# A token mixer, a norm, a router and gates placed inside an edge sort, and list building moved behind a convolution

### Which function is being tuned?

```python
# stage 0, a mixer over the pairs (i, k)
a = pair_repr @ Wa + ba
b = pair_repr @ Wb + bb
g = jax.nn.sigmoid(pair_repr @ Wg + bg)
ab = jnp.einsum('bijk,bikl->bijl', a, b)
return g * ab @ Wo + bo
# stage 1, a mixture of 8 experts, the best two of each token
rw, re = jax.lax.top_k(jax.nn.softmax(logits, axis=-1), TOP_K)
out = tokens
for e in range(E):
    h = jax.nn.gelu(tokens @ w1[e] + b1[e], approximate=False)
    out = out + combine[:, e:e + 1] * (h @ w2[e] + b2[e])
# stage 3, gates of four experts out of graph attention over 262,144 random edges
e = jax.nn.leaky_relu(a_src[src] + a_dst[dst], negative_slope=0.2)
ee = jnp.exp(e - jax.ops.segment_max(e, dst, num_segments=M)[dst])
denom = jax.ops.segment_sum(ee, dst, num_segments=M)
agg = jax.ops.segment_sum(h[src] * (ee / (denom[dst] + 1e-16))[:, :, None], dst, num_segments=M)
```

### Which lines change?

It has these parts.

- SP loads the edges ahead of x. VectorE's small constants (`spread_out`, `flip`) are made before its wait for the edges. The reciprocal of the first norm is done at step (4, 3) of the sort, its scalings at (5, 4) and (5, 1).
- `l0_tensor` and `l0_scalar` stand behind `l0_first`, before the sort's own part on PE and ScalarE. They use banks 4 to 7. The biases bb and bo are added by a matmul of one row of ones; ScalarE adds ba and copies b. VectorE's sixteen products (`l0_product`) stand at steps 44 to 51 and 60 to 67.
- The add to x, the norm of stage 1 and its router become twelve units (`l0_units`), two for each k from 12 to 17, on VectorE at bits 6 and 2, on PE and ScalarE before every fourth half. The router's results share bank 4.
- The gates of stage 1 are made at step (18, 6); their exponentials on ScalarE stand behind its part of the sort.
- `below` gets a buffer of its own. `block_turn` is taken out, so the 128 block gathers wait only for the counting; `image_zero(2)` stands before them.
- `ends_vector` moves from the FFN of stage 1 to group 10 of the second convolution, `starts_tensor` to 11, `places_vector` to 13. `list_fields`, `list_lasts` and `list_joins` move into `graph_vector`, behind "s3_tok". SP's transfer for `prev_dst` goes behind the four of the tables.

```diff
+PRODUCTS = (44, 60)
+ENDS_AT, STARTS_AT, PLACES_AT = 10, 11, 13
...
-            below = sb("below", [P, 8, 2048], BF16, r)
+            sb("below_iota", [P, 8192], F32, r)
...
+        with region() as r:
+            below = sb("below", [P, 8, 2048], BF16, r)
...
+        def router_at(st, E, h):
+
+            return bank[4][:, h * TPB * E:(h + 1) * TPB * E] if st == 1 else bank[4 + h][:, 0:TPB * E]
...
-                if i == 3:
+                if i == 3 and st != 1:
...
-                    gate_exp(a, st, 1)
+                    if st != 1:
+                        gate_exp(a, st, 1)
...
-            gate_vector(v, link, st)
+            if st != 1:
+                gate_vector(v, link, st)
...
-                if s == 7 * NS and meanwhile is not None:
-                    meanwhile()
...
-            pe.wait_ge(S("spread_out"), 1)
...
+            pe.wait_ge(S("spread_out"), 1)
...
+            bb = W[0, "bb"][0:1].unsqueeze(1).broadcast_to([1, 8, C])
+            pe.wait_ge(S("s0_a"), 16)
...
+                    nc.tensor.matmul(bank[4 + g % 2][C:P, :].rearrange("p (i l) -> p i l", l=C), ones_f[0:1, 0:C], bb, start=True, stop=False)
...
-                pe.wait_ge(S("s0_a"), 16)
...
+        def rows_out(pe, n):
             gl = g_l[:, :].rearrange("l (h f) -> l h f", f=P)
...
+            if n == 0:
+                pe.wait_ge(S("s0_gab"), 16)
+            else:
+                pe.wait_ge(S("s0_out"), n)
+            nc.tensor.matmul(bank[5][:, :].rearrange("p (h w) -> p h w", w=C), ones_f[0:1, :], W[0, "bo"][0:1].unsqueeze(1).broadcast_to([1, 8, C]),
+                             start=True, stop=False)
+            for h in range(8):
+                m = nc.tensor.matmul(bank[5][:, h * C:(h + 1) * C], gl[:, 8 * n + h, :], W[0, "Wo"], start=False, stop=(h == 7))
+            m.then_inc(S("s0_out_t"), 1)
+
+        def l0_units(k):
+
+            if k == 12:
+                return (-1, 0)
+            return (2 * (k - 13) + 1, 2 * (k - 13) + 2)
+
+        def unit_tensor(pe, u):
+            if u + 1 < 8:
+                rows_out(pe, u + 1)
+            if u >= 0:
+                tail_tensor(pe, 1, u)
+
+        def unit_scalar(a, u):
+            if u >= 0:
+                tail_scalar(a, 1, u)
+
+        def unit_vector(v, u):
+            n = u + 1
+            if n < 8:
+                v.wait_ge(S("s0_out_t"), n + 1)
+                v.tensor_tensor(x_pair[:, group(n)], bank[5][:, :], x_pair[:, group(n)], ALU.add).then_inc(S("s0_out"), 1)
+            if u >= 0:
+                tail_vector(v, 1, u)
+            if u == 10:
+                v.sem_inc(done(0)[0], 1)
...
-                nc.scalar.activation(g_l[:, j * 512:(j + 1) * 512], bank[4 + (j + 2) % 4][0:C, :], ACT.Sigmoid, bias=W[0, "bg"]).then_inc(S("s0_g"), 1)
+                nc.scalar.activation(g_l[:, j * 512:(j + 1) * 512], bank[4 + (j + 2) % 4][0:C, :], ACT.Sigmoid, bias=W[0, "bg"])
+                nc.scalar.activation(a_k[:, j * 512:(j + 1) * 512], bank[4 + (j + 2) % 4][C:P, :], ACT.Identity, bias=W[0, "ba"][C:P]).then_inc(S("s0_a"), 1)
+            for g in range(16):
+                c0 = (g % 8) * 8
+                a.wait_ge(S("s0_b_t"), g + 1)
+                if g >= 8:
+                    a.wait_ge(S("s0_ab_t"), g - 7)
+                nc.scalar.copy(b_h[:, c0:c0 + 8, :], bank[4 + g % 2][C:P, :].rearrange("p (i l) -> p i l", l=C)).then_inc(S("s0_b"), 1)
             a.wait_ge(S("sort_zeroed"), ZEROED)
...
-            v.wait_ge(*weights_in(0))
...
-            link(v.tensor_tensor(x, x, W[0, "bo"].unsqueeze(1).broadcast_to([P, IMG, IMG]), ALU.add))
...
-                v.wait_ge(S("s0_g"), j + 1)
-                v.tensor_scalar(a_k[:, j * 512:(j + 1) * 512], bank[4 + (j + 2) % 4][C:P, :], W[0, "ba"][C:P], None, ALU.add).then_inc(S("s0_a"), 1)
+
+        def l0_product(v, g):
...
+            c0 = (g % 8) * 8
+            if g == 0:
+                v.wait_ge(S("s0_a"), 16)
+            v.wait_ge(S("s0_ab_t"), g + 1)
+            dst = gl[:, g // 8, :, c0:c0 + 8]
+            v.tensor_tensor(dst, dst, bank[6 + g % 2][0:C, :].rearrange("l (c j) -> l j c", j=C), ALU.mult).then_inc(S("s0_gab"), 1)
...
-            pe.wait_ge(S("y_ready"), at(1, "y_ready") + 8)
...
-            prod16 = a_dst_e[:, 0:NT * GE, :].rearrange("p (t g) h -> p t (g h)", g=GE)
+            prod16 = a_dst_e[:, EPP // 2:EPP // 2 + NT * GE, :].rearrange("p (t g) h -> p t (g h)", g=GE)
...
             v.sem_inc(S("s3_tok"), 1)
+            list_fields(v, link)
+            list_lasts(v, link)
+            list_joins(v, link)
             v.wait_ge(S("s3_prev_dst"), 16)
             link(v.tensor_tensor(join[:, 0:1], dst_f[:, 0:1], prev_dst[:, 0:1], ALU.is_equal))
             v.sem_inc(S("s3_joined"), 1)
...
-            sp.wait_ge(S("s3_last_dst"), 1)
-            sp.dma_start(prev_dst[1:P, :], last_dst[0:P - 1, :]).then_inc(S("s3_prev_dst"), 16)
...
                 sp.dma_start(adst_v[b], a_dst[:, :, :].rearrange("p (t b) f -> p t b f", b=B)[:, :, b, :]).then_inc(S("s3_tables"), 16)
+            sp.wait_ge(S("s3_last_dst"), 1)
+            sp.dma_start(prev_dst[1:P, :], last_dst[0:P - 1, :]).then_inc(S("s3_prev_dst"), 16)
...
+            g.wait_ge(*done(0))
+            image_zero(g, 2)
...
             for n in range(NB):
-                block_turn(g, n)
                 g.indirect_dma_start(out=blocks[:, n, :], out_offset=None, in_=sorted_d[:, :], in_offset=at(found_i[:, n:n + 1])).then_inc(S("block_in"), 16)
-            g.wait_ge(*done(0))
-            image_zero(g, 2)
...
-        def block_turn(g, n):
-
-            if n < 8:
-                if n:
-                    g.wait_ge(S("s0_a"), 2 * n)
-            elif n < 40:
-                half, step = divmod(n - 8, 16)
-                g.wait_ge(S("s0_b") if step < 8 else S("s0_gab"), 8 * half + step % 8 + 1)
-            elif n < 64:
-                g.wait_ge(S("s0_out"), (n - 40) // 3 + 1)
-            elif n < 88:
-                g.wait_ge(S("chan"), at(1, "chan") + (n - 64) // 3 + 1)
-            else:
-                g.wait_ge(S("scaled"), at(1, "scaled") + (n - 88) // 2 * 2 + 2)
...
                 if kind == "half":
+                    if n % 4 == 0 and n:
+                        for u in l0_units(11 + n // 4):
+                            unit_tensor(pe, u)
...
             for n in range(2 * TURNS):
+                if n % 4 == 0 and n:
+                    for u in l0_units(11 + n // 4):
+                        unit_scalar(a, u)
...
                 nc.scalar.copy(lanes(keys[:, 1 - HALF_IN[n], :], lane), lanes(psum[:, 0:EPP], lane)).then_inc(S("sort_lanes"), 1)
+            for h in range(2):
+                gate_exp(a, 1, h)
...
+            v.wait_ge(S("c_ready"), READY)
+            link(v.tensor_copy(spread_out[:, :, :].rearrange("p t (b c) -> p t b c", b=2),
...
+            v.sem_inc(S("spread_out"), 1)
+            link(v.tensor_copy(flip_i, iota_p))
...
             v.wait_ge(S("sort_edges"), 16)
...
-            v.wait_ge(S("c_ready"), READY)
...
-                if kind == "step" and k == 8 and bit == 7:
-                    v.wait_ge(S("std"), 8)
-                    v.reciprocal(rstd0[:, :, :], rstd0[:, :, :]).then_inc(S("rstd"), 8)
-                if kind == "step" and k in (10, 11) and bit == k - 1:
-                    for n in range(4 * (k - 10), 4 * (k - 10) + 4):
-                        ln_scale(v, 0, n)
+                if kind == "step":
+                    taken += 1
+                    if (k, bit) == (4, 3):
+                        v.wait_ge(S("std"), 8)
+                        v.reciprocal(rstd0[:, :, :], rstd0[:, :, :]).then_inc(S("rstd"), 8)
+                    if (k, bit) in ((5, 4), (5, 1)):
+                        for n in range(4 if bit == 1 else 0, 8 if bit == 1 else 4):
+                            ln_scale(v, 0, n)
+                    for first, at_step in ((0, PRODUCTS[0]), (8, PRODUCTS[1])):
+                        if at_step <= taken < at_step + 8:
+                            l0_product(v, first + taken - at_step)
+                    if 12 <= k < 18 and bit in (6, 2):
+                        unit_vector(v, l0_units(k)[int(bit == 2)])
+                    if (k, bit) == (18, 6):
+                        gate_vector(v, link, 1)
...
 
+            edges_sync(sp)
             sp.dma_start(x_pair[:, :], d["x"].rearrange("b c h w -> (b c) (h w)")).then_inc(S("x_in"), 16)
-            edges_sync(sp)
...
+            def beside_tensor(pe, g):
+                if g == STARTS_AT:
+                    starts_tensor(pe)
+                if g >= 8 and g % 2 == 0:
+                    table_tensor(pe, g // 2 - 4)
+
             l0_first(pe)
+            l0_tensor(pe)
             sort_tensor(pe)
+            pe.wait_ge(S("subs_read"), 8)
...
-                if st == 0:
-                    l0_tensor(pe)
...
-                    starts_tensor(pe)
...
             l0_first_scalar(a)
+            l0_scalar(a)
...
```

(12 more changed lines are left out.)

75 lines of the change are left out of this document (12 added, 63 removed).

### Where does the old version spend its time?

How to read it: one execution, slowest core, us unless ns; L and a number is a source line. 1 busy time by engine, 2 the same in 40 slices (tenths; PEclk the granted TensorE clock), 3 DMA queues, 4 the chain that set the end, 5 groups by cost and what they waited for, 6 DMA issues and landing times.

```text
span 2776.1 us, 20290 instructions
## 1 busy us (share of the span) xinstructions
PE 1389.2 (50%) x6502; PEld 642.8 (23%) x6502; DVE 1478.5 (53%) x2323; ACT 647.3 (23%) x1138; POOL 815.6 (29%) x870
## 2 busy tenths in 40 slices
PE   1022111798969750000000000248987999979889
PEld 0021111585224210000000000114444222224432
DVE  7999999635566404111111111587325655566566
ACT  1010000104621450010010100124014666630043
POOL 2000000255410578777777776700000000000000
PEclk8555555557979775555555555559988999989989
DMA  9920000000000841111111111301000000000000
GB/s 227 204 61 0 0 0 15 4 10 15 9 22 1 55 151 15 17 17 20 17 19 17 17 19 16 131 1 24 0 1 4 1 1 1 1 7 0 0 0 31
DMA packets 69686, 79.72 MB, mean 29 GB/s; under 512 B 43472, under 2 KB 61536, under 8 KB 67040
## 3 DMA queue, kind: packets, MB, share of 16 engines
q1 hardware_dynamic: 38976, 60.51, 10.0%
q0 software_dynamic: 26016, 9.69, 3.4%
q10 hardware_dynamic: 4608, 8.39, 0.9%
HBM read 30.03 MB, written 48.50 MB: 28 GB/s over the span
## 4 chain that ended last, share of the span: by engine, by line
PE 37%; DVE 27%; POOL 18%; issue 9%; DMA 2%; ACT 1%; POOLq 0%; DVEq 0%; ACTq 0%; SPq 0%
POOL rows L2007 13%; DVE keys L2277 11%; PE bank L1032 9%; PE bank L547 7%; PE bank L584 7%; PE bank L487 2%; PE bank L455 2%; POOL keys L2013 2%; POOL scratch_start L1987 2%; DMA rows<-scratch_row,idx_ring 2%; DVE x_pair L1542 2%; PE bank L569 2%; PE bank L1175 1%; PE bank L1184 1%; POOL rows L1995 1%
## 5 line engine op out<-in xcount | busy, mean ns | idle before, releaser
L2007 POOL DMA_INDIRECT rows<-scratch_row,idx_ring x512 | 501.8, 980 | 162.9 <-issue 158.3
L1603 PE MATMUL bank<-ident,last 128*20 128x128 f32 x3 | 0.8, 402 | 742.9 <-DVEq L1840 742.9
L2277 DVE TENSOR_TENSOR keys<-keys 128x1024 f32<-128x1024 f32 (+1 forms) x388 | 353.4, 952 | 7.5
L793 DVE TENSOR_TENSOR hid<-hid,bank 128x512 f32<-128x512 f32 (+1 forms) x256 | 232.2, 949 | 185.8 <-PE bank L569 184.6
L2141 POOL DMA_INDIRECT keys<-scratch_sorted,weights_odd x128 | 125.2, 978 | 605.0 <-DVEq L2330 499.7
L1799 DVE TENSOR_TENSOR z<-rows,a_dst_e 128x64 f32<-128x64 f32 x34 | 10.0, 293 | 508.1 <-DMA rows<-scratch_row,idx_ring 508.1
L648 ACT ACTIVATE hid<-bank,weights_odd 128x512 f32<-128x512 f32 x384 | 240.9, 684 | 153.1 <-PE bank L547 151.8
L547 PE MATMUL bank<-wide,weights_odd 64*128 64x512 f32 x768 | 227.7, 672 | 14.4 <-ACT hid L648 14.3
L584 PE MATMUL bank<-hid,weights_odd 128*64 128x512 f32 x768 | 208.6, 624 | 0.5 <-DVE hid L793 0.5
L1032 PE MATMUL bank<-wide,weights_even 128*128 128x512 f32 x416 | 186.8, 604 | 9.2 <-DVE x_pair L1097 8.4
L1603 PEld LDWEIGHTS bank<-ident,last 128*20 128x20 f32 x3 | 0.3, 108 | 743.8 <-issue 743.7
(11 more groups left out here) (432 smaller groups left out, 2380.7 us busy)
## 6 DMA issues: line engine op xcount, KB each, us to landing
scratch_sums<-wide SPq DMA_DIRECT2D x12, 2048.0 KB, 72.6
rows<-scratch_row,idx_ring POOLq DMA_INDIRECT x544, 2.4
scratch_y<-keys ACTq DMA_DIRECT2D x32, 256.0 KB, 2.4
scratch_sums<-sums_out SPq DMA_DIRECT2D x34, 192.0 KB, 1.9
y_low<-scratch_y SPq DMA_DIRECT2D x6, 1024.0 KB, 6.3
scratch_start<-wide SPq DMA_DIRECT2D x2, 2048.0 KB, 16.8
a_dst_e<-scratch_start SPq DMA_DIRECT2D x1, 4096.0 KB, 14.6
keys<-scratch_sorted,weights_odd POOLq DMA_INDIRECT x136, 2.7
```

The lines of the kernel that those rows point to most:

```text
L793: v.tensor_tensor(blocks, blocks, bank[4 + b][:, :].unsqueeze(1).broadcast_to([P, KS, 512]), ALU.mult).then_inc(S("scaled"), 1)
L2007: g.indirect_dma_start(out=rows[:, b, c, :], out_offset=None, in_=row_d[:, :], in_offset=at(idx_ring[:, b, c:c + 1])).then_inc(s_gath[b], 16)
L2277: m = v.tensor_tensor(o, p, q, op)
```

### What were the times without the change?

| | us |
|---|---|
| runs of the kernel before, three | 2777.03, 2785.37, 2787.04 |
| their median | 2785.37 |
| the profiled execution | 2777.86 |
| its span in the trace | 2776.1 |
| PE busy in the span | 1389.2 |
| VectorE busy | 1478.5 |
| ScalarE busy | 647.3 |
| POOL busy | 815.6 |

### Faster or slower?

Faster: a run takes 4.3% less time than it did.

The changed kernel took 2659.5 us (median of 4 runs, 2657.87 to 2666.05) against 2781.2 (4 runs) for the kernel before: 0.957 of it, 95% interval 0.954 to 0.960. The forecast was 2679, from a range of 2655 to 2720. The profiled execution took 2666.05 us, the longest of the four, with a span of 2664.3, 111.8 less than before; the forecast's sum was 100.7 less.

What follows compares the result with a forecast made beforehand. The prediction held serial time behind VectorE's sort to bound the kernel, with PE and ScalarE idle beside the sort. Terms: -150.5 + 51.3 + 4 - 0.5 - 10 + 0 + 4 + 1 = -100.7, giving 2677, stated as 2679; range 2655 to 2720.

Steps and rivals of the forecast that it cites:

- The main step: Mixer, add, norm, router and gates leave the stretch behind the sort: -150.5 us; work put into the sort on VectorE: +51.3.
- The units' cover: In the sort, two units of one stage stand four steps apart, 9.8 us, hiding PE's work: 0, without cover up to 43.
- The sort's terms: VectorE's added work in the sort: products, adds, reciprocals, scalings and gates 49.3 us, gaps 2 us, together +51.3.
- The ninth product: In the sort, VectorE's ninth product waits once for PE's matmuls at 1.2 GHz: about 4 us (0 to 8).
- The front: Before the sort, edges loaded first gain little because POOL's fill holds VectorE's conversion: -0.5 us (0 to -6.1).
- a start-up of 17.2 us: Between counting and the FFN's first scaling: six pairs of ups at 1.2 GHz, 12.5 us, and about 4.7 for the rest.
- the wait of 8.16: PE's wait behind `ends_vector` in the FFN's last rows goes, with slower following work: -10 us (-7 to -12).
- the wait came later: In the second convolution, PE waits for VectorE behind `ends` and `places`, the same kind of wait, later: 0 (-6 to +8).
- The gathers: 128 block gathers take 164 us from the counting's end, wanted after 185 us in the convolution: hidden by 20 us.
- The rival's bound of 1.45 us a gather: Late block gathers meeting VectorE's instructions hold `ends` from 1.45 us each; at 1.7 they cost 33 us; chance 0.03.
- the forecast's 4: In the graph, four long list instructions beside POOL's scatters each let one scatter through: +4 us (0 to +13).
- The experts: In the graph, experts start some 34 us later behind `prev_dst`, so ScalarE's first exponential comes late: +1 us (0 to +14).

Runs made afterwards that it cites:

- the twelve units together: The changed kernel with its twelve units of add, norm and router not spread over the sort but one after another ahead of the gates; 2727.02 us.

### Why was the prediction right, and where it was off?

**The main step held.** Serial time went to idle engines, and VectorE's waits went with it: 155.0 us out, 52.8 back. The units' cover was the condition, and without it 67.5 are lost.

**The sort's terms.** VectorE's busy time rose by 43.1 us, not 51.3. The gates are busy for 17.1 us, where I had counted the 19.8 that they spanned; the 2 us for gaps did not come, since many instructions start a little ahead of the end of the one before (2.8 us more of such overlap in all); and the sort's own instructions are 0.9 shorter. The ninth product waited 6.1 instead of 4: a group with its bias matmul took 3.85 instead of 3.55. The front gave 0 instead of 0.5, for the reason that the prediction gave, now measured at 6 us.

**Start-up, FFN, convolution: the step that was off is TensorE's level.** I priced six pairs of ups at the low one, in a start-up of 17.2 us; it ended at the second pair: 12.7. In the FFN the wait of 8.16 went as forecast, and 3.6 us more: PE's busy time fell by 5.5 us where I had put 1.9, at a granted clock of 0.96 instead of 0.90 (the first 7.7 us of its loop, for one, were no longer at 0.80). In the convolution the wait came later, as said, 9.71 instead of 8.37 us; but the low level came with it and was over before the end. The last 32 small matmuls took 3.66 us; before they took:

```profile
909.29 6.87 PE L1582 MATMUL bank<-weights_odd,wide 128*128 128x32 f32 x32
```

From PE's last wait for VectorE to the tables it is 11.2 instead of 16.8 us, which covers the 5.4. The Trainium skill (TensorE: Matmul & The Clock Gate, Part 1: The HAM clock gate) says that the number of slow matmuls differs from run to run of one kernel. The two traces of the changed kernel agree in the FFN, where PE is busy for 100.1 and 101.2 us at 0.97 and 0.95; at the convolution's end both have 3.66.

The start-up was 12.7 to 14.3 us in every kernel that left it alone, so its 4.5 us are the change's. The FFN was 113.3 to 115.6 long in eight of the nine kernels that left it and the start-up alone, but 119.3 with the twelve units together, so its further 3.6 hang on the level. The 5.4 do too: with the places in one block the last 32 matmuls took 3.66 in nine of ten traces (4.04 in the tenth), but the kernel before was traced once, and whether its 6.87 is regular is not shown.

**The gathers.** Their margin was 4.8 us instead of 20: start-up, FFN and the way to group 10 were 171 us, not 185, and the last gather has to land. The rival's bound of 1.45 us a gather should have been about 1.32; from the first to the last they took 1.28 each.

**The graph.** POOL's scatters beside the lists, and two of the lists' instructions on VectorE:

```profile
802.17 2.43 POOL L1998 DMA_INDIRECT scratch_start<-a_dst,weights_odd  x1 [32.08 <-DVEq L1768]
804.90 1.71 POOL L1998 DMA_INDIRECT scratch_start<-a_dst,weights_odd  x1 [0.31 <-issue]
...
814.20 2.06 POOL L1998 DMA_INDIRECT scratch_start<-a_dst,weights_odd  x1 [0.30 <-issue]
...
805.77 2.29 DVE L1683 SCALAR_TENSOR_TENSOR keys<-dst_f 128x2048 f32<-128x2048 f32 x1
810.49 2.29 DVE L1685 TENSOR_REDUCE last_dst<-keys 128x1 f32<-128x2048 f32 x1
```

The three conversions stretch two scatters (2.43 and 1.71 instead of 0.98), the two comparisons and the join one each (2.01, 2.08, 2.06); the reduction at 810.49 stretches none. That is 5.4 us for the forecast's 4. The experts, put at +1 (0 to +14), cost 0 in the first profile and 3.41 in the second; the prediction's own working, 1047 against 1047.86, gave 0.

**What was to show it wrong.** Two of the three signs came, and the time was right all the same: VectorE's idle time in the sort is 21.4, over the 20, with 43.1 us of work where 51.3 were forecast; and ScalarE's first exponential does hold POOL in most runs, for 2 to 4 us. PE's clock in the FFN, 0.96, is far above 0.5. The first scatter came 121.5 us earlier and the loop's first gather 116.2, where about 105 and 100 were forecast. The bounds of the terms add up to 2654 to 2723, not to 2653 to 2712.

**Behind the loop's first gather** the changed kernel had 4.3 us more in its profile (1732.6 against 1728.3); the same code took 1721.5 to 1732.6 in the kernels above.

### What carries over to other kernels?

Work moved under a long stage costs its own time on the busy engine plus whatever that engine then waits for, so place the pieces at the distance at which the other engines are done, and measure it by taking the distance away. A transfer chain that was hidden by the stage that you shorten comes to the fore: look at its new margin before you leave its consumer where it was. Edits of a few us should be judged by the waits and ends of their own stage in the trace, since the whole varies by more with TensorE's level.

### What did the runs show of the hardware that I had not expected?

From 540 to 570 us PE was fully busy at 0.50, and ups in the FFN reached the higher level (1.00 from 570.4 us) within 4 us of a start after 6.5 us of idleness. Equal code from the loop on took 1721.5 to 1732.6 us, with PE busy for 847 to 858 us as its level went. And one fill of 6.92 us on POOL kept a VectorE copy of 0.43 us for 7.23. The same happens in the convolution after the change: beside POOL's iota of 1.84 us at 768.25, a VectorE instruction of 128x64, one of some 0.2 us, takes 1.92 at 768.22, inside PE's wait of 9.71.
